# Local attention scores on eight Trainium2 cores: two heads in one zero-padded matmul, or one matmul per head

## The chip, the cores and the metric

The kernel runs on the 8 cores of one Trainium2 chip, as one program with other data on each core and no exchange between them. The metric is the device time of the slowest core in microseconds (us). TensorE multiplies, VectorE and GpSimd (POOL) and ScalarE do elementwise work, SyncE issues transfers; each engine works through its own list in order, and semaphores tie the lists together.

## The reference, cut to what matters

A sequence of 2048 tokens with 128 channels goes through a modulated attention layer and then through six layers of local attention and FFN. The part that the change touches is the scores of the local attention: 16 heads of 64 channels, windows of 32 queries that see 64 keys (their own window and the one before).

```python
def local_attention(q, k, v):
    bq = q.reshape(b, h, nw, w, d)            # w = WINDOW = 32, d = 64
    bk2, bv2 = (look(bk), look(bv))           # 64 keys a window: the one before and its own
    sim = jnp.einsum('bhwie,bhwje->bhwij', bq, bk2) * QK_SCALE
    sim = jnp.where(mask, -jnp.finfo(sim.dtype).max, sim)
    attn = jax.nn.softmax(sim, -1)
    out = jnp.einsum('bhwij,bhwje->bhwie', attn, bv2)
```

All arithmetic is float32.

## The kernel before

Each core computes its own share of the tokens (319 on the first core, 247 on each other) plus the tokens in front that the windows of the six layers look back on. A first stage of about 110 us does the modulated attention. Then come 20 tiles of 128 tokens (`TILES`, numbered `e`): for each layer, the tiles that are still needed. One of the 20 gives only keys (`KEYS_ONLY`), so 19 are "asked"; three of these keep only their upper 64 queries (`UPPER_HALF`; `blocks(e)` gives the blocks of 64 queries that are live).

A tile is a chain through all engines: projection to queries and keys (TensorE, line 495), rotation (VectorE, lines 1069 to 1080, and POOL), norms (VectorE and ScalarE), transposes of keys and queries to channels by tokens (TensorE, line 370), copies out of PSUM (ScalarE: `keys_kept`, line 792, and `queries_kept`, line 804), scores (TensorE, `scores`, line 551), mask and maxima (VectorE, lines 1139 and 1147), exponential (ScalarE, line 811), normalisation (POOL), transposes of the probabilities, values (line 576), heads (line 592), output projection (line 603), residual (VectorE, line 1163) and the FFN (lines 624 and 644, residual at line 1204, with a fix of one column at line 1210). Everything is done in two halves `h` of 8 heads.

The order of work is written out by hand: each engine has a loop over `n` in which the steps of several tiles are interleaved. `need(engine, name, e)` waits for the semaphore `name` to have counted tile `e`. On TensorE a round is: `scores(n, 1)`, key transposes, queries of the next tile, `scores(n, 0)`, windows and keys of the next tile, heads and output of the tile before, probabilities, values, FFN of the tile before with the transposes of the next tile's keys and queries among them (queries of half 1, then of half 0), and `down` last. On ScalarE `queries_kept(n - 1, 1)` stands ahead of `values_kept(n - 2, 0)` (line 823) and `shifted_input(n)` (lines 758 and 759); `queries_kept(n - 1, 0)` and `keys_kept(n - 1, 0)` follow.

After the transposes, the 128 partitions of a block of 128 columns are the 64 channels of an even head (partitions 0 to 63) and of the odd head after it (64 to 127). There are 4 such pairs `p` in a half, and 4 windows `w` in a tile. `queries_kept` writes the queries into `QTz`, which has twice the columns: for each pair and window 64 columns, 32 for the even head (rows 64 to 127 zero) and 32 for the odd one (rows 0 to 63 zero). The zeros are written once by POOL at the start. One matmul of 128 rows and 64 columns thus gives the scores of both heads for a window. The output rows are `64 * (w % 2)`, 64 of them, and windows 2 and 3 have the columns after those of 0 and 1, all in one PSUM bank per half. `QTz` is one buffer, so the copy waits for the scores of the tile before; the key buffer `KT` is one, too.

Of the kernel before, what the change touches and what calls it, by code (L numbers as in the profile page):

```python
# [18 lines left out]
ACT = mybir.ActivationFunctionType  # L19
# [3 lines left out]
P = 128  # L23
# [3 lines left out]
H, DH = 16, 64  # L27
PR = H // 2
W = 32
NK = 2 * W  # L30
# [73 lines left out]
def program(nc, x, xo, wq, bq, wk, bk, wv, bv, wqkv, qs, ks, wo, lng, lnb, w1, b1, w2, b2, c, wmod,  # L104
# [3 lines left out]
    with ctx:  # L108
        def sb(name, *shape, dt=F32):
            return ctx.enter_context(nc.sbuf_tensor(name, [P, *shape], dt))  # L110

        def sem(name):
            return ctx.enter_context(nc.semaphore(name))
# [12 lines left out]
        xa = sb("xa", PAD + OWN)  # L126
        xb = sb("xb", 1 + OWN)
        x1 = sb("x1", OWN)
        QTz = [sb("QTz%d" % i, 2 * 1024) for i in range(1)]
        KT = [sb("KT%d" % i, PR * (P + W)) for i in range(1)]  # L130
        small = sb("small", 1152)
        arena = sb("arena", 190 * P)
# [65 lines left out]
        def bank(i):  # L198
            return ps[:, BANK * i:BANK * i + BANK]
# [6 lines left out]
        trq = (bank(7), bank(5))  # L206
        sc = (bank(6), bank(4))
# [11 lines left out]
        def half_of(bufs, e, h):  # L219

            b = bufs[e % len(bufs)]
            n = b.shape[1] // 2
            return b[:, n * h:n * h + n]

        def KTh(e, h):
            return half_of(KT, e, h).rearrange("p (a t) -> p a t", a=PR // 2)
# [25 lines left out]
        S = {n: sem("p" + n) for n in names + [n + h for n in halved for h in "01"]}  # L252
# [8 lines left out]
        def need(eng, name, e):  # L261

            if e >= 0:
                eng.wait_ge(S[name], sum(1 for i in range(min(e, E - 1) + 1) if name in of_keys or i not in KEYS_ONLY))

        def live(e):
            return 0 <= e < E

        def asked(e):

            return live(e) and e not in KEYS_ONLY

        def blocks(e):

            return slice(1, 2) if e in UPPER_HALF else slice(0, 2)

        def by_block(ap, e):

            return ap.rearrange("p (a w k) -> p a w k", a=PR // 2, w=2)[:, :, blocks(e), :]
# [5 lines left out]
        def spread(ap, e):  # L285

            return per_block(ap, e)[:, :, :, None].broadcast_to([P, PR // 2, 2 - blocks(e).start, NK])

        def layer(e):
            return TILES[e][0]  # L290

        def tile(e):
            return TILES[e][1]

        def slot(e):
            return TILES[e][0] % 2
# [69 lines left out]
        def _(pe):  # L366
            mm = nc.tensor.matmul

            def tr(o, i, n=P):
                return nc.tensor.transpose(o, i, ident[0:n, 0:n])  # L370
# [4 lines left out]
            for t in range(OT):  # L375
                last = tr(b6[:, P * t:P * t + P], xtok[:, t, :])
# [4 lines left out]
            for j in range(6):  # L381
                last = mm(b7[:, j:j + 1], wmod_s[:, j * P:(j + 1) * P], silu, start=True, stop=True)
# [56 lines left out]
            for i, (s, q0, n) in enumerate(CHUNKS):  # L439
# [4 lines left out]
                o = 2 * BANK * (i % 3)  # L444
                for c0 in range(0, n, BANK):
                    w = min(BANK, n - c0)
                    last = mm(ps[:, o + c0:o + c0 + w], kT0[:, P * s:P * s + P],  # L447
                              qT0[:, OWN + q0 + c0:OWN + q0 + c0 + w], start=True, stop=True)
# [36 lines left out]
            for t in REST:  # L485
                last = tr(bank(1)[:, P * (t - 1):P * t], x1[:, P * t:P * t + P])
# [53 lines left out]
            def scores(e, h):  # L540
                if asked(e):
                    need(pe, "a_QT%d" % h, e)
                    need(pe, "a_KT%d" % h, e)
                    if h == 1:
                        need(pe, "v_kk0", e)
                    Qz = half_of(QTz, e, h).rearrange("p (a w m) -> p a w m", a=PR // 2, w=4)
                    K3 = KTh(e, h)
                    for p in range(PR // 2):
                        for w in range(2 * blocks(e).start, 4):
                            o = P * p + 64 * (w // 2)  # L550
                            last = mm(sc[h][64 * (w % 2):64 * (w % 2) + 64, o:o + 64],  # L551
                                      Qz[:, p, w, :], K3[:, p, W * w:W * w + NK], start=True, stop=True)
                    last.then_inc(S["t_sc%d" % h], 1)

            def probs_by_key(e, h):
# [93 lines left out]
            for n in range(-1, E + 1):  # L649
# [12 lines left out]
                if n == -1:  # L662
                    pe.wait_ge(v_xn2, OT)
                    for t in REST:
                        last = tr(bank(2)[:, P * (t - 1):P * t], x2n[:, t, :])
# [19 lines left out]
        def _(act):  # L685
            A = nc.scalar.activation
# [44 lines left out]
            for i, (s, q0, n) in enumerate(CHUNKS):  # L731
                act.wait_ge(v_nm, i + 1)
                d = ps[:, 2 * BANK * (i % 3):2 * BANK * (i % 3) + n]
# [61 lines left out]
            def queries_kept(e, h):  # L795

                if asked(e):
                    need(act, "t_trq%d" % h, e)
                    need(act, "t_sc%d" % h, e - len(QTz))
                    Qz = half_of(QTz, e, h).rearrange("p (a w r q) -> p a w r q", a=PR // 2, w=4, r=2)  # L800
                    q4 = trq[h].rearrange("p (a w q) -> p a w q", a=PR // 2, w=4)
                    for r in range(2):
                        w = 2 * blocks(e).start
                        last = A(Qz[DH * r:DH * r + DH, :, w:, r, :], q4[DH * r:DH * r + DH, :, w:], ACT.Copy)  # L804
                    last.then_inc(S["a_QT%d" % h], 1)

            def exponentials(e, h):
                if asked(e):
# [447 lines left out]
        @block.gpsimd  # L1256
        def _(pool):
            G = nc.gpsimd
            for q_ in QTz:
                G.memset(q_[:, :], 0.0)  # L1260
            for k_ in KT:
                G.memset(k_[:, :], 0.0)
            G.memset(epsc, LN_EPS)
            G.memset(xa[:, 0:PAD], 0.0)
            G.memset(smax, 0.0)
            G.memset(nq_x, 1.0)
            G.memset(xb[:, :], 0.0).then_inc(g_init, 1)

            def groups(ap):
                return ap.rearrange("p (h k) -> p h k", h=H // 2)  # L1270

            def scaled_tables(e):
                if live(e):
                    for name in ("v_qq0", "v_qq1", "v_kk0", "v_kk1"):
                        need(pool, name, e - 2)
                    pool.wait_ge(s_scl, 96 * (layer(e) + 1))
                    G.tensor_tensor(tabs[e % 2], tabb[:, tile(e) * 4 * DH:(tile(e) + 1) * 4 * DH],  # L1277
                                    scl[:, slot(e) * 4 * DH:(slot(e) + 1) * 4 * DH], ALU.mult)\
                        .then_inc(S["g_tab"], 1)

            def queries_rotated(e, h):
                if asked(e):
                    need(pool, "v_qq%d" % h, e)
                    q_ = half_of(qc, e, h)
                    G.tensor_tensor(q_, q_, half_of(qsn, 0, h), ALU.add).then_inc(S["g_qr%d" % h], 1)  # L1285

            def keys_rotated(e, h):
                if live(e):
                    need(pool, "v_kk%d" % h, e)
                    k_ = half_of(kc, e, h)  # L1290
                    G.tensor_tensor(k_, k_, half_of(ksn, 0, h), ALU.add).then_inc(S["g_kr%d" % h], 1)  # L1291

            def normed_queries(e, h):
                if asked(e):
                    need(pool, "v_rs", e)
                    need(pool, "g_qr%d" % h, e)
                    q_ = groups(half_of(qc, e, h))
                    G.tensor_tensor(q_, q_, rk[e % 2][:, 8 * h:8 * h + 8][:, :, None].broadcast_to([P, H // 2, DH]),  # L1298
                                    ALU.mult).then_inc(S["g_qn%d" % h], 1)

            def scores_below_max(e, h):
                if asked(e):
                    need(pool, "v_mx%d" % h, e)
                    s_ = by_block(half_of(sm, e, h), e)
                    G.tensor_tensor(s_, s_, spread(smax[:, 8 * h:8 * h + 8], e), ALU.subtract).then_inc(S["g_sub%d" % h], 1)  # L1305

            def probabilities(e, h):
                if asked(e):
                    need(pool, "v_ri%d" % h, e)
                    p_ = by_block(half_of(pr, e, h), e)  # L1310
                    G.tensor_tensor(p_, p_, spread(rinv[:, 8 * h:8 * h + 8], e), ALU.mult).then_inc(S["g_pn%d" % h], 1)  # L1311

            pool.wait_ge(t_x2T, 1)
            pool.wait_ge(s_tab, 32)
            for n in range(-1, E + 1):
                keys_rotated(n - 1, 0)
                scores_below_max(n - 1, 1)
                queries_rotated(n, 0)
                queries_rotated(n, 1)
                scores_below_max(n - 1, 0)  # L1320
                scaled_tables(n + 1)
                probabilities(n - 1, 1)
                probabilities(n - 1, 0)
                keys_rotated(n, 1)
                normed_queries(n, 1)
                normed_queries(n, 0)
# [40 lines left out]
```

## Time and profile before

| | us |
|---|---|
| three timed runs | 513.26, 513.89, 516.62 |
| median | 513.89 |
| the profiled execution, its time | 516.47 |
| its span on the slowest core (first to last instruction) | 514.7 |

| engine | busy us | share of the span | instructions |
|---|---|---|---|
| TensorE matmul | 448.8 | 87% | 3620 |
| TensorE weight load | 307.8 | 60% | 3620 |
| VectorE | 381.5 | 74% | 943 |
| ScalarE | 385.4 | 75% | 762 |
| POOL | 236.8 | 46% | 223 |

A float32 matmul of the source leaves two MATMUL records and two records of weight loads (a transpose leaves one of each). Matmuls are pipelined, so the duration of one is longer than the step from one to the next, and their ends are modelled. PE is TensorE, PEld its weight loads, DVE VectorE, ACT ScalarE, SP SyncE; "L551" is line 551. PSUM is `ps` in the rows.

### The profile page before, as it was taken

How to read it: one execution, taken by the hardware profiler on the slowest of the kernel's cores; microseconds unless marked ns; L12 is line 12 of the kernel's file. 1: busy time of each engine (PE TensorE's matmuls, PEld its weight loads, DVE VectorE, ACT ScalarE, POOL GpSimd, SP SyncE). 2: the span in 40 equal slices, each digit the busy share in tenths (PEclk: the TensorE clock that was granted, in tenths of full speed). 3: DMA queues.
4: the chain of work that ended last, by engine and by line, in shares of the span. 5: the costliest groups of instructions: out<-in, count | busy, mean ns of one | idle time of the engine just before them, and what ended most of it. 6: DMA issues, size and time to landing. Idle time of an engine off the chain costs nothing.

```text
span 514.7 us, 10963 instructions; the slowest of 8 cores (511.1 to 514.7 us)
## 1 busy us (share of the span) xinstructions
PE 448.8 (87%) x3620; PEld 307.8 (60%) x3620; DVE 381.5 (74%) x943; ACT 385.4 (75%) x762; POOL 236.8 (46%) x223
## 2 busy tenths in 40 slices
PE   3899989637799989779999999999999999998874
PEld 3354435215476766546667667677676776776763
DVE  5657774385798866688888789789888889879622
ACT  1635564134589988758999989999998999998874
POOL 2000000034765644386576576566565666646500
PEclk9988999776899999889999999999999999999995
DMA  7666000000000000600000600051002300000000
GB/s 171 169 213 201 1 1 1 0 0 0 1 6 8 2 2 2 204 10 3 2 2 8 202 10 1 2 181 37 3 1 84 123 1 1 3 1 1 3 1 15
DMA packets 21283, 21.57 MB, mean 42 GB/s; under 512 B 7278, under 2 KB 19180, under 8 KB 20332
## 3 DMA queue, kind: packets, MB, share of 16 engines
q1 hardware_dynamic: 20796, 20.41, 13.1%
q10 hardware_dynamic: 432, 0.46, 0.5%
q8 instruction: 30, 0.49, 0.4%
q14 instruction: 25, 0.20, 0.1%
HBM read 20.67 MB, written 0.20 MB: 41 GB/s over the span
## 4 chain that ended last, share of the span: by engine, by line
PE 60%; DVE 24%; issue 9%; ACT 3%; POOL 2%; DMA 1%; DVEq 1%; SPq 0%; ACTq 0%; POOLq 0%
PE ps L370 11%; PE ps L495 9%; PE ps L624 6%; PE ps L447 6%; PE ps L551 5%; PE ps L576 5%; PE ps L603 4%; PE ps L592 4%; DVE small L1094 4%; PE ps L644 3%; PE ps L458 2%; PE ps L476 2%; DVE small L1155 2%; DVE arena L1183 2%; DVE small L1087 1%
## 5 line engine op out<-in xcount | busy, mean ns | idle before, releaser
L370 PE MATMUL ps<-ident,arena 128*128 128x128 f32 x568 | 96.9, 295 | 38.9 <-DVE arena L1183 15.5
L370 PEld LDWEIGHTS ps<-ident,arena 128*128 128x128 f32 x568 | 68.1, 148 | 73.6 <-DVE arena L1183 23.4
L495 PE MATMUL ps<-wqkvb,arena 128*128 128x512 f32 x156 | 81.8, 628 | 6.3 <-issue 4.4
L1305 POOL TENSOR_TENSOR arena<-arena,small 128x512 f32<-128x512 f32 (+1 forms) x38 | 37.2, 978 | 75.9 <-DVE small L1147 75.9
L1298 POOL TENSOR_TENSOR arena<-arena,small 128x512 f32<-128x512 f32 x38 | 48.6, 1296 | 46.5 <-DVE small L1112 46.5
L1277 POOL TENSOR_TENSOR arena<-tabb,scl 128x256 f32<-128x256 f32 x20 | 14.8, 738 | 95.2 <-PE ps L370 95.2
L1285 POOL TENSOR_TENSOR arena<-arena 128x512 f32<-128x512 f32 x38 | 47.8, 1279 | 19.9 <-DVE arena L1070 19.9
L1291 POOL TENSOR_TENSOR arena<-arena 128x512 f32<-128x512 f32 x40 | 50.8, 1269 | 8.3 <-DVE arena L1080 8.3
L576 PE MATMUL ps<-arena 64*128 64x256 f32 x304 | 47.9, 441 | 2.6 <-ACT arena L817 2.3
L551 PEld LDWEIGHTS ps<-KT,QTz 128*64 128x64 f32 x1120 | 37.2, 142 | 20.5 <-ACT QTz L804 14.0
L804 ACT ACTIVATE QTz<-ps 64x512 f32<-64x512 f32 (+1 forms) x76 | 42.4, 558 | 4.9 <-PE ps L370 3.9
L551 PE MATMUL ps<-KT,QTz 128*64 128x64 f32 x1120 | 42.3, 229 | 3.6 <-ACT KT L792 2.6
L823 ACT ACTIVATE arena<-ps 128x1024 f32<-128x1024 f32 x38 | 38.7, 1019 | 2.6 <-PE ps L576 2.0
L592 PEld LDWEIGHTS ps<-arena,wqkvb 128*64 128x64 f32 x608 | 32.8, 137 | 13.0 <-issue 12.9
L1311 POOL TENSOR_TENSOR arena<-arena,small 128x512 f32<-128x512 f32 (+1 forms) x38 | 37.2, 979 | 6.3 <-DVE small L1156 6.2
L603 PE MATMUL ps<-arena,wob 128*128 128x128 f32 x304 | 39.3, 283 | 0.0
L447 PE MATMUL ps<-arena 128*128 128x512 f32 (+3 forms) x80 | 36.5, 607 | 1.8 <-ACT ps L734 1.8
L495 PEld LDWEIGHTS ps<-wqkvb,arena 128*128 128x128 f32 x156 | 25.8, 196 | 19.9 <-issue 16.9
L603 PEld LDWEIGHTS ps<-arena,wob 128*128 128x128 f32 x304 | 35.6, 192 | 3.3 <-ACT arena L829 3.3
L592 PE MATMUL ps<-arena,wqkvb 128*64 128x128 f32 x608 | 37.4, 276 | 0.0
L576 PEld LDWEIGHTS ps<-arena 64*128 64x128 f32 x304 | 29.7, 209 | 12.3 <-ACT arena L817 6.8
L624 PE MATMUL ps<-arena,w1b 128*128 128x128 f32 (+1 forms) x228 | 35.6, 298 | 1.3 <-ACT arena L845 1.3
(131 smaller groups left out, 889.8 us busy)
## 6 DMA issues: line engine op xcount, KB each, us to landing
wqkvb<-in_L_ffn_Wqkv SPq DMA_DIRECT2D x6, 1536.0 KB, 8.7
wob<-in_L_ffn_Wo SPq DMA_DIRECT2D x6, 512.0 KB, 8.6
w1b<-in_L_ffn_W SPq DMA_DIRECT2D x6, 341.0 KB, 3.3
arena<-const_own_mask SPq DMA_DIRECT2D x1, 1216.0 KB, 9.0
arena<-in_L_attn_x SPq DMA_DIRECT2D x4, 256.0 KB, 7.8
w2b<-in_L_ffn_W SPq DMA_DIRECT2D x12, 64.0 KB
tabb<-const_rotary SPq DMA_DIRECT2D x1, 512.0 KB, 9.3
arena<-in_L_wmod ACTq DMA_DIRECT2D x1, 384.0 KB, 7.2
```

Source lines behind the costliest of these rows:

```text
L370: return nc.tensor.transpose(o, i, ident[0:n, 0:n])
L447: last = mm(ps[:, o + c0:o + c0 + w], kT0[:, P * s:P * s + P], qT0[:, OWN + q0 + c0:OWN + q0 + c0 + w], start=True, stop=True)
L495: return mm(o, xs[e % 2][:, W:], wqkvb[:, w:w + 512], start=True, stop=True)
L551: last = mm(sc[h][64 * (w % 2):64 * (w % 2) + 64, o:o + 64], Qz[:, p, w, :], K3[:, p, W * w:W * w + NK], start=True, stop=True)
L576: last = mm(yp[h][:, o:o + 256].rearrange("p (a m) -> p a m", a=PR // 2), xw[e % 2][rows, P * par:P * par + P], half_of(pT, e, h)[rows, :] ...
L592: last = mm(o.rearrange("p (w q) -> p w q", w=4), wqkvb[:, w:w + DH], y4[:, :, j // 2, j % 2, :], start=True, stop=True)
L603: last = mm(op, wob[:, w:w + P], half_of(osb, e, h)[:, P * p:P * p + P], start=(h == 1 and p == 0), stop=(h == 0 and p == PR // 2 - 1))
L624: last = mm(o[0:kn, P * j:P * j + P], w1b[:, w:w + kn], xnT, start=True, stop=True)
L804: last = A(Qz[DH * r:DH * r + DH, :, w:, r, :], q4[DH * r:DH * r + DH, :, w:], ACT.Copy)
L1285: G.tensor_tensor(q_, q_, half_of(qsn, 0, h), ALU.add).then_inc(S["g_qr%d" % h], 1)
L1291: G.tensor_tensor(k_, k_, half_of(ksn, 0, h), ALU.add).then_inc(S["g_kr%d" % h], 1)
L1298: G.tensor_tensor(q_, q_, rk[e % 2][:, 8 * h:8 * h + 8][:, :, None].broadcast_to([P, H // 2, DH]), ALU.mult).then_inc(S["g_qn%d" % h], 1)
```

## The change

The queries are copied as they are, 128 partitions and half the columns, into one of two buffers `QT`. The scores of each head are a matmul of their own: 64 rows (the head's channels), 32 columns (its queries of one window) and the same 64 keys as moving columns. The output rows are the same as before: `64 * (w % 2) + 32 * r` for head `r` of the pair. The copy waits for the scores of two tiles before. The zeros and their clearing are gone.

```diff
-        QTz = [sb("QTz%d" % i, 2 * 1024) for i in range(1)]
+        QT = [sb("QT%d" % i, 1024) for i in range(2)]
...
-                    Qz = half_of(QTz, e, h).rearrange("p (a w m) -> p a w m", a=PR // 2, w=4)
+                    Q3 = half_of(QT, e, h).rearrange("p (a t) -> p a t", a=PR // 2)
                     K3 = KTh(e, h)
                     for p in range(PR // 2):
                         for w in range(2 * blocks(e).start, 4):
-                            o = P * p + 64 * (w // 2)
-                            last = mm(sc[h][64 * (w % 2):64 * (w % 2) + 64, o:o + 64],
-                                      Qz[:, p, w, :], K3[:, p, W * w:W * w + NK], start=True, stop=True)
+                            for r in range(2):
+                                ch, row, o = slice(DH * r, DH * r + DH), 64 * (w % 2) + W * r, P * p + 64 * (w // 2)
+                                last = mm(sc[h][row:row + W, o:o + 64], Q3[ch, p, W * w:W * w + W],
+                                          K3[ch, p, W * w:W * w + NK], start=True, stop=True)
                     last.then_inc(S["t_sc%d" % h], 1)
...
-                    need(act, "t_sc%d" % h, e - len(QTz))
-                    Qz = half_of(QTz, e, h).rearrange("p (a w r q) -> p a w r q", a=PR // 2, w=4, r=2)
-                    q4 = trq[h].rearrange("p (a w q) -> p a w q", a=PR // 2, w=4)
-                    for r in range(2):
-                        w = 2 * blocks(e).start
-                        last = A(Qz[DH * r:DH * r + DH, :, w:, r, :], q4[DH * r:DH * r + DH, :, w:], ACT.Copy)
-                    last.then_inc(S["a_QT%d" % h], 1)
+                    need(act, "t_sc%d" % h, e - len(QT))
+                    A(half_of(QT, e, h).rearrange("p (a w q) -> p a w q", a=PR // 2, w=2)[:, :, blocks(e), :],
+                      trq[h].rearrange("p (a w q) -> p a w q", a=PR // 2, w=2)[:, :, blocks(e), :],
+                      ACT.Copy).then_inc(S["a_QT%d" % h], 1)
...
-            for q_ in QTz:
-                G.memset(q_[:, :], 0.0)
```

## Rows read from the trace of the kernel before

**Rows 1.** Spans of the cores, with their mean granted TensorE clock: the slowest.

```profile
core 3: 514.7 us, clock 0.934
```

**Rows 2.** The page: busy time by engine, and the chain that ended last.

```profile
PE 448.8 (87%) x3620; PEld 307.8 (60%) x3620; DVE 381.5 (74%) x943; ACT 385.4 (75%) x762; POOL 236.8 (46%) x223
...
PE 60%; DVE 24%; issue 9%; ACT 3%; POOL 2%; DMA 1%; DVEq 1%; SPq 0%; ACTq 0%; POOLq 0%
```

**Rows 3.** The chain in order of time, 309.5 to 313 us: start, us, what.

```profile
309.51 0.89 PE ps L644 x6
310.40 1.08 PE ps L551 x32
311.48 0.59 PE ps L370 x4
312.07 0.88 PE ps L495 x2
```

**Rows 4.** Timeline, 308.9 to 320.3 us: start, us, engine, line, operation [idle before].

```profile
308.92 1.20 ACT L804 ACTIVATE QTz<-ps 64x512 f32<-64x512 f32 x2 [0.18 <-PE ps L370]
310.83 0.21 DVE L1210 TENSOR_SCALAR xa<-xa,small 64x1 f32<-64x1 f32 x1
311.07 0.34 ACT L758 ACTIVATE arena<-xa 64x160 f32<-64x160 f32 x1
311.53 0.69 DVE L1139 TENSOR_TENSOR arena<-ps,maskb 128x512 f32<-128x512 f32 x1 [0.49 <-PE ps L551]
312.97 0.69 DVE L1069 TENSOR_TENSOR arena<-ps,arena 128x512 f32<-128x512 f32 x1
313.75 1.15 PE L551 MATMUL ps<-KT,QTz 128*64 128x64 f32 x32
317.95 2.05 PE L603 MATMUL ps<-arena,wob 128*128 128x128 f32 x16
320.08 0.25 DVE L1163 TENSOR_TENSOR xb<-ps,xa 128x128 f32<-128x128 f32 x1
```

**Rows 5.** Windows, two periods: length, busy us by engine (records), granted clock, DMA.

```profile
310.33:329.15 18.82, 18.04 (x183) 13.36 (x182) 16.34 (x38) 17.67 (x36) 12.38 (x11) 1.00 0.01 1
329.15:347.24 18.09, 17.16 (x151) 12.44 (x151) 14.71 (x37) 16.48 (x36) 10.62 (x11) 1.00 0.41 126
```

**Rows 6.** Groups by line and form, TensorE: busy us, mean ns | idle before.

```profile
L551 PE MATMUL ps<-KT,QTz 128*64 128x64 f32 x1120 | 42.3, 229 | 3.6 <-ACT KT L792 2.6 <-ACT QTz L804 1.0
```

**Rows 7.** Windows of L551, then of L576 (matmuls, loads in flight in each).

```profile
310.32:310.35 0.02, 0.01 (x2) 0.01 (x2) 1.00 0.00 0
310.45:310.49 0.04, 0.04 (x4) 0.04 (x6) 1.00 0.00 0
310.57:310.61 0.04, 0.04 (x8) 0.04 (x6) 1.00 0.00 0
...
303.25:303.34 0.09, 0.09 (x2) 0.09 (x2) 1.00 0.00 0
303.57:303.77 0.20, 0.20 (x4) 0.18 (x2) 1.00 0.00 0
```

**Rows 8.** Groups by line and form, ScalarE.

```profile
L804 ACT ACTIVATE QTz<-ps 64x512 f32<-64x512 f32 x64 | 37.8, 591 | 4.2 <-PE ps L370 3.3
L817 ACT ACTIVATE arena<-ps 128x512 f32<-128x512 f32 x38 | 22.4, 589 | 1.9 <-PE ps L370 1.8
L778 ACT ACTIVATE arena<-ps 128x256 f32<-128x256 f32 x19 | 7.2, 380 | 0.0
L804 ACT ACTIVATE QTz<-ps 64x256 f32<-64x256 f32 x12 | 4.5, 378 | 0.7 <-PE ps L370 0.5
```

**Rows 9.** Waits (total us, times, longest), and the chain's pieces at L804.

```profile
PEld ps L551 <- ACT QTz L804: 14.0, 17, 1.9
...
119.02 0.60 ACT QTz L804
...
481.60 0.48 ACT QTz L804
```

## The prediction

> **What bounds the kernel now.** I read the spans of the cores first: core 3 is the slowest, with a mean granted clock of 0.934 [rows 1]. The profiled execution took 516.47 us outside and 514.7 us from first to last instruction, 2.6 us above the median of 513.89; I make the sum against 516.47 and carry the difference over to the median, since every term is small or is a count times a duration. Then the page: TensorE is busy for 87% of the span, VectorE for 74%, ScalarE for 75%, and the chain that ended last runs through TensorE for 60% and VectorE for 24%, through ScalarE only for 3% [rows 2]. So a microsecond on TensorE is likely to count and one on ScalarE is not. The chain in one steady tile shows it: the last mapping of the FFN, the first burst of scores, four transposes and the first two query records follow each other on TensorE with no gap, 1.08 us of it the scores [rows 3]. The timeline of the same tile shows who stands behind them. VectorE masks the scores of half 1 as soon as they are there (311.53), and its next work, the rotation of the next queries, starts at 312.97 just as TensorE delivers them. The second burst (half 0, at 313.75) is on no piece of the chain in this tile, but TensorE goes on from it without a gap to the output matmuls, which end at 320.00, and VectorE's residual, which needs them, starts at 320.08, right behind its own queue [rows 4]. Both bursts thus have at most about 0.1 us to spare before more TensorE time moves the tile.
>
> **Pass-through.** Two periods from one first burst to the next compare a tile with full bursts and one with bursts half as long: 18.82 and 18.09 us, 0.73 apart, at a clock of 1.00 in both [rows 5]. Shorter bursts there also mean shorter VectorE and ScalarE work.
>
> **The score matmuls.** A source matmul leaves two MATMUL records and two loads. The 1120 records [rows 6] are 32 full bursts (16 source matmuls, 32 records) and 6 half bursts of the three tiles that keep only their upper half; the copies of the queries come in the same ratio, 64 and 12 [rows 8]. The change makes 32 source matmuls of a full burst, 64 records: 2240 in all, each of 64 rows and 32 columns with the same 64 moving columns. What it costs hangs on how many run at once. In the burst at 310.33 the number of MATMULs begun is 4 at 310.45 and 8 at 310.57: two more every 0.06 us [rows 7]. They are the two column halves of the array, since neighbours in the loop alternate between output rows 0 to 63 and 64 to 127, and each half is on its own pace: 16 full-width records with twice the moving columns take 2.05 us [rows 4], 0.12 to 0.13 each, so one at a time. The values matmuls, 64 rows each, also begin in twos, one on each half of the rows: 2, then 4 [rows 7]. So row halves run beside each other and column halves too. After the change four neighbours lie on four separate places (rows 0 to 63 with columns 0 and 64, rows 64 to 127 with columns 32 and 96), and each place gets 16 records in a full burst, as each column half does now. If they run four at once, a burst still has 16 steps of 0.06 us and costs 1.08 us: **0**. If only two run at once, it has 32 steps: 16 x 0.06 = 0.96 us more in a full burst and 0.48 in a half one, 32 x 0.96 + 6 x 0.48 = 33.6 us on TensorE. These are the bounds, 0 and +33.6. No row shows rows and columns split together. I take the lower end, because both kinds of splitting show overlap here, and because at the start of the burst two loads and two matmuls begin within 0.02 us [rows 7], so handing out the records is quick at least for a few. The gap between the last score matmul and the next transpose stays. The trace has nothing that shortens a burst either, since the moving columns per place are unchanged. For four staggered starts instead of two I add 0.01 us per burst, 0.4 us.
>
> **The copies of the queries.** Before, 64 copies of 64 partitions x 512 take 591 ns and 12 of 64 x 256 take 378 [rows 8]. After, one copy of all 128 partitions each: a 128x512 one takes 589 ns and a 128x256 one 380, so partitions cost nothing and 32 x 0.59 + 6 x 0.38 = 21.2 us of ScalarE's 385.4 goes. What covers it: in the steady tile the copies of half 1 end at 310.12, and the burst begins at 310.33, when TensorE has finished the FFN mapping [rows 3, 4]. So finishing 0.6 us earlier only lengthens a wait. Behind it ScalarE copies the values; the copy of the next tile's input, which begins at 311.07, needs the value that VectorE writes just before that [rows 4], and waiting for it swallows the 0.6 us. The loads of the scores are put down as waiting 14.0 us for these copies [rows 9], but a load stands ready well before its matmul can run; the chain holds the second copy of a pair at only five bursts, from 0.60 us at the first to 0.48 at the last [rows 9]. Removing these gives 5 x 0.6 = 3.0 us at most, and 0 at least, where the transposes of the other half, which stand between on TensorE, end no earlier than the copy. Nothing tells the ends apart, so I take the middle, **-1.5 us**.
>
> **The second buffer.** A copy now waits for the scores two tiles back, not one. A period is 18.8 us [rows 5] and the scores follow their copy within about 2 us [rows 4], so the scores of the tile before are done some 16 us before a copy starts: the old wait cost 0 and the new one costs 0. The clearing of the zero-padded buffer goes from POOL at the start; POOL has only 2% of the chain [rows 2], and the first copies come some 100 us later: 0. No DMA and no queue order changes, and no wait is added.
>
> **Sum.** 0 + 0.4 - 1.5 = -1.1 us: 516.47 becomes 515.4, and the median 513.89 becomes **512.8 us**.
>
> **Rivals.** (a) *Two at a time.* The four places share row halves and a PSUM bank; if a score matmul starts only when the one two before it has ended, a burst takes 32 steps. For it: no row shows four at once, and the two row halves in the values matmuls write two different banks, whereas here both write one. Against it: the two column halves write one bank already. It decides from a full burst of about 1.28 us on (0.2 x 35 bursts x a pass-through of 0.9 = 6.3, less the 1.1 above, is 5.2 us). With a pass-through between 0.73 / 0.96 = 0.76 [rows 5] and 1, 33.6 us become 25.5 to 33.6, less 1.1: 538 to 546, **542 us**. The Trainium skill (TensorEngine Tiling (Array Packing), Restrictions and Gotchas) says that different row tiles cannot access one PSUM bank at the same time; by that rule this case would be the true one. No run here shows it yet, and in the values matmuls the two banks keep the rule.
>
> (b) *The feed of TensorE.* Twice as many instructions (128 loads and matmuls in a full burst) must be handed over in the same 1.08 us. Before, 64 in 1.08 us, 17 ns each, is the densest that a whole burst shows [rows 3]; whether half of that is possible is open. If 17 ns were the floor, the price is that of (a); if it is nil, 0. Halfway, +0.5 us in a full burst, 17 us on TensorE, some 15 on the end: **527 us**, with a spread from 518 to 537. The Trainium skill (TensorEngine Tiling (Array Packing), Instruction Overhead) gives a matmul about 60 cycles whatever its size. At 2.4 GHz that is an estimate of 25 ns, 64 of them 1.6 us in place of 0.93, and the total by it would be some 20 us higher. It speaks against this change, but the trace agrees with it only in that two in 0.06 us do not break it.
>
> (c) *ScalarE reaches further.* If half of the 14.0 us of [rows 9] went, the time is **506 us**. For it: ScalarE has 75%. Against: the chain has only 3% on it.
>
> **How the numbers follow.** Forecast 0.56 (own range 510 to 515), (b) 0.20, (a) 0.18, (c) 0.06. About 1% (5.1 us) is what a measurement can tell from no change: faster 0.06, within it 0.56, slower 0.38. The range leaves out (a) and the far ends of (c) and (b): 507 to 537.
>
> **What would show it.** In the profile after: 2240 score records; a full burst that takes 1.05 to 1.1 us to the next transpose (1.3 to 1.6 for (b), 2.0 for (a)); MATMULs begun rising by four in 0.06 us; 38 copies of 590 and 380 ns and ScalarE near 364 us; the steady period still 18.8 us. The prediction is wrong if the burst grows by 0.15 us or more, or if the steady period falls although the burst has not.

## The result, and the profile after

The changed kernel takes 511.87 us in the median (19 runs, 510.54 to 512.93), the kernel before 513.62 in the runs beside it. Some executions of any of these kernels show a lower granted clock on one die and take some per cent longer; all times here and below are of the others. The ratio is 0.9964, with a 95% interval from 0.9954 to 0.9974: 1.85 us less. In a second comparison it is 0.9959 (0.9945 to 0.9974). The forecast was 1.1 us less, with a range from 507 to 537.

The page of the kernel after, part 1 and the chain, beside [rows 2]:

```profile
PE 440.3 (86%) x4740; PEld 301.5 (59%) x4740; DVE 380.4 (75%) x943; ACT 360.7 (71%) x724; POOL 235.1 (46%) x222
...
PE 51%; DVE 31%; issue 11%; ACT 2%; POOL 2%; DMA 1%; DVEq 1%; SPq 0%; POOLq 0%; ACTq 0%
```

TensorE has 1120 matmul records more. That it is busy for less time than in [rows 2] is not the work of the change: the profile of [rows 2] has stretches at a granted clock of 0.81, and in a second profile of the kernel before, taken for the control below, TensorE is busy for 438.9 us, and its chain has 48% on TensorE and 30% on VectorE:

```profile
PE 438.9 (86%) x3620; PEld 301.9 (59%) x3620; DVE 380.5 (74%) x943; ACT 384.3 (75%) x762; POOL 236.7 (46%) x223
...
PE 48%; DVE 30%; issue 13%; ACT 4%; POOL 2%; DMA 2%; DVEq 1%; SPq 0%; ACTq 0%; POOLq 0%
```

VectorE is unchanged. Groups by line and form after, the score matmuls and their loads (L552) and the copy of the queries (L801), beside [rows 6] and [rows 8]:

```profile
L552 PE MATMUL ps<-KT,QT 64*32 64x64 f32 x2240 | 40.6, 223 | 1.6 <-ACT KT L793 1.6
L552 PEld LDWEIGHTS ps<-KT,QT 64*32 64x32 f32 x2240 | 34.5, 110 | 18.2 <-issue 15.6 <-ACT QT L801 0.7
...
L801 ACT ACTIVATE QT<-ps 128x512 f32<-128x512 f32 x32 | 19.1, 598 | 4.4 <-PE ps L370 4.0
...
L801 ACT ACTIVATE QT<-ps 128x256 f32<-128x256 f32 x6 | 2.3, 384 | 0.6 <-PE ps L370 0.5
```

The copies went from 42.3 to 21.4 us, 20.9 less where 21.2 was worked out. How the matmuls of a full burst begin shows in the windows of L552 after (start and end of the window, its length, matmuls and loads in flight), beside [rows 7]:

```profile
306.20:306.25 0.05, 0.05 (x4) 0.05 (x8) 1.00 0.00 0
306.28:306.30 0.02, 0.02 (x8) 0.02 (x10) 1.00 0.00 0
306.33:306.36 0.03, 0.03 (x12) 0.03 (x8) 1.00 0.00 0
306.38:306.42 0.03, 0.03 (x16) 0.03 (x8) 1.00 0.00 0
```

Before, two more were in flight every 0.06 us; now it is four more. The four places of the array do run at once, each with 16 records, and all four write one PSUM bank, on separate output rows. The chain after, around a steady tile, beside [rows 3]:

```profile
305.35 0.89 PE ps L645 x6
306.24 1.03 PE ps L552 x64
307.27 0.59 PE ps L370 x4
```

A full burst with twice the records is 1.03 us long where it was 1.08. The steady period has not followed. The same two periods after, beside [rows 5]:

```profile
306.17:324.98 18.81, 18.05 (x248) 13.22 (x247) 16.33 (x38) 16.25 (x34) 12.36 (x11) 1.00 0.00 1
324.98:343.03 18.05, 17.12 (x184) 12.31 (x183) 14.68 (x37) 15.63 (x33) 10.63 (x11) 1.00 0.43 123
```

They are 18.81 and 18.05 where they were 18.82 and 18.09. The timeline after tells why the 0.05 us does little, and where the copy's 0.6 us goes:

```profile
304.76 0.60 ACT L801 ACTIVATE QT<-ps 128x512 f32<-128x512 f32 x1 [0.18 <-PE ps L370]
305.25 1.02 ACT L821 ACTIVATE arena<-ps 128x1024 f32<-128x1024 f32 x1
...
306.67 0.21 DVE L1208 TENSOR_SCALAR xa<-xa,small 64x1 f32<-64x1 f32 x1
306.92 0.34 ACT L759 ACTIVATE arena<-xa 64x160 f32<-64x160 f32 x1 [0.65 <-DVE xa L1208]
307.26 0.33 ACT L760 ACTIVATE arena<-xa 64x160 f32<-64x160 f32 x1
```

The next tile's input (L759) waits 0.65 us for VectorE's residual, which hangs on the FFN mapping ahead of the burst and not on the burst. TensorE's next queries, at 307.69, need that input. Both savings end in this wait.

They are visible where no FFN stands between. One such place is the tile before the one that gives keys only. The timelines of TensorE there, first before, then after:

```profile
182.94 1.15 PE L551 MATMUL ps<-KT,QTz 128*64 128x64 f32 x32 [1.65 <-ACT KT L792]
```

```profile
178.60 1.10 PE L552 MATMUL ps<-KT,QT 64*32 64x64 f32 x64 [0.78 <-ACT KT L793]
```

TensorE's idle time ahead of that burst fell by 0.87 us. Little of it is kept: in the median of the eight cores the distance from the first burst of this tile to its second is 0.9 us shorter than in the second profile of the kernel before, and the distance from there to the next burst 0.7 us longer.

### The profile page after: what moved, and what is told of

It reads as the page before. It is cut to its first block, busy times and chain, and to the rows that moved or that the text cites. A ratio compares the mean times of both kernels' runs of the same rounds, so it can differ in the third digit from the quotient of the medians.

```text
span 510.2 us, 13162 instructions; the slowest of 8 cores (505.7 to 510.2 us)
## 1 busy us (share of the span) xinstructions
PE 440.3 (86%) x4740; PEld 301.5 (59%) x4740; DVE 380.4 (75%) x943; ACT 360.7 (71%) x724; POOL 235.1 (46%) x222
## 4 chain that ended last, share of the span: by engine, by line
PE 51%; DVE 31%; issue 11%; ACT 2%; POOL 2%; DMA 1%; DVEq 1%; SPq 0%; POOLq 0%; ACTq 0%
PE ps L370 11%; PE ps L625 6%; PE ps L495 6%; PE ps L577 5%; PE ps L552 5%; DVE small L1092 5%; PE ps L447 4%; PE ps L645 3%; DVE small L1153 3%; PE ps L458 2%; PE ps L476 2%; PE ps L604 2%; PE ps L593 2%; DVE arena L1067 2%; DVE arena L1137 2%
## 5 line engine op out<-in xcount | busy, mean ns | idle before, releaser
L370 PE MATMUL ps<-ident,arena 128*128 128x128 f32 x568 | 98.5, 295 | 40.7 <-DVE arena L1181 16.3
L495 PE MATMUL ps<-wqkvb,arena 128*128 128x512 f32 x156 | 80.2, 617 | 6.3 <-issue 4.4
L577 PE MATMUL ps<-arena 64*128 64x256 f32 x304 | 46.0, 428 | 4.1 <-ACT arena L815 4.0
L552 PEld LDWEIGHTS ps<-KT,QT 64*32 64x32 f32 x2240 | 34.5, 110 | 18.2 <-issue 15.6
L552 PE MATMUL ps<-KT,QT 64*32 64x64 f32 x2240 | 40.6, 223 | 1.6 <-ACT KT L793 1.6
L577 PEld LDWEIGHTS ps<-arena 64*128 64x128 f32 x304 | 28.6, 201 | 13.1 <-ACT arena L815 7.9
L1128 DVE TENSOR_TENSOR arena<-arena,small 128x512 f32<-128x512 f32 x40 | 27.7, 692 | 10.2 <-POOL arena L1287 9.5
L1192 DVE SCALAR_TENSOR_TENSOR arena<-ps,b1c,arena 128x128 f32<-128x128 f32 (+1 forms) x57 | 16.4, 343 | 25.3 <-PE ps L625 22.0
```

The source lines that it names most:

```text
L495: return mm(o, xs[e % 2][:, W:], wqkvb[:, w:w + 512], start=True, stop=True)
L552: last = mm(sc[h][row:row + W, o:o + 64], Q3[ch, p, W * w:W * w + W], K3[ch, p, W * w:W * w + NK], start=True, stop=True)
L577: last = mm(yp[h][:, o:o + 256].rearrange("p (a m) -> p a m", a=PR // 2), xw[e % 2][rows, P * par:P * par + P], half_of(pT, e, h)[rows, :] ...
```

## The experiments

Every run is compared with the kernel before on its own chip. "Burst" is a full burst up to the next transpose.

### The changed kernel again, and one buffer

> The changed kernel itself, beside its parts. Every theory: ratio 0.9964 within 0.001, full burst 1.03 us to the next transpose, four matmuls begun every 0.056 us.

0.9959 (0.9945 to 0.9974), median 511.29 us, burst 1.03. The result repeats.

```diff
-        QT = [sb("QT%d" % i, 1024) for i in range(2)]
+        QT = [sb("QT%d" % i, 1024) for i in range(1)]
```

> The changed kernel with one buffer QT in place of two. All theories: the scores of the tile before end some 16 us before the copy, so the same as the changed kernel, 0.9964 within 0.001. If the second buffer carries the gain: 1.000.

0.9945 (0.9931 to 0.9958), median 510.67, a little below the 0.9964 within 0.001 that was expected. The second buffer carries none of the gain. Whether one buffer is 0.1% better, these intervals, which overlap, do not say.

### The two parts alone

Only the matmuls changed, on the zero-padded buffer with its two copies:

```diff
-                            last = mm(sc[h][64 * (w % 2):64 * (w % 2) + 64, o:o + 64],
-                                      Qz[:, p, w, :], K3[:, p, W * w:W * w + NK], start=True, stop=True)
+                            for r in range(2):
+                                ch, row, o = slice(DH * r, DH * r + DH), 64 * (w % 2) + W * r, P * p + 64 * (w // 2)
+                                last = mm(sc[h][row:row + W, o:o + 64], Qz[ch, p, w, W * r:W * r + W],
+                                          K3[ch, p, W * w:W * w + NK], start=True, stop=True)
```

> Matmul per head, but on the zero-padded buffer as it was, with its two copies and one buffer. Theory A (both parts count): full burst 1.03 in place of 1.08 us, on the chain about once a tile, 19 x 0.05 = 0.9 us less, the copies' waits at the first tiles stay: ratio 0.998. Theory B (only the copies count): burst 1.03, ratio 1.000. Theory C (fewer array cells at work let the clock stay at full level more often): ratio 0.9965, all of the gain, and the granted clock of core 3 above 0.95 as after the change.

1.0020 (1.0005 to 1.0035). The burst is 1.03 us, yet nothing is gained. Since no theory gave that, I ran it again later:

> The variant with only the matmuls changed, once more, since 1.002 is more than any theory gave. If it is real: 1.0005 to 1.0035 again. If it was of those executions: 0.999 to 1.000.

1.0015 (0.9997 to 1.0032); by this run 1.000, theory B's number, is not ruled out. So alone the shorter burst brings no gain, and perhaps costs 0.1 to 0.2%. Its timeline shows what it meets, in the steady tile:

```profile
308.03 1.20 ACT L805 ACTIVATE QTz<-ps 64x512 f32<-64x512 f32 x2
...
309.25 0.60 ACT L793 ACTIVATE KT<-ps 128x512 f32<-128x512 f32 x1
309.99 1.10 PE L552 MATMUL ps<-KT,QTz 64*32 64x64 f32 x64
```

The copy of the keys stands behind the two query copies on ScalarE. It ends at 309.85, and the second burst starts 0.14 us later. That is the distance at which a burst follows a key copy that it was waiting for: it is also 0.14 at 182.94 and 178.60 (the key copies there end at 182.80 and 178.46), where TensorE stood idle. The start from the first burst to the second is 3.41 us, against 3.42 before the change (310.33 to 313.75) and 3.40 after it (306.17 to 309.57), so this tile shows the hold but has almost nothing to win.

Only the copies changed, with one matmul of 128 rows and 64 columns as before:

```diff
-                            for r in range(2):
-                                ch, row, o = slice(DH * r, DH * r + DH), 64 * (w % 2) + W * r, P * p + 64 * (w // 2)
-                                last = mm(sc[h][row:row + W, o:o + 64], Q3[ch, p, W * w:W * w + W],
-                                          K3[ch, p, W * w:W * w + NK], start=True, stop=True)
+                            o, c = P * p + 64 * (w // 2), W * min(w, 2)
+                            last = mm(sc[h][64 * (w % 2):64 * (w % 2) + 64, o:o + 64],
+                                      Q3[:, p, c:c + 64], K3[:, p, W * w:W * w + NK], start=True, stop=True)
```

> One copy of 128 partitions into two buffers, but one matmul of 128 rows and 64 columns per window and pair, without zeros, so that it mixes two heads and two windows (what it computes is not the scores). Theory A: burst 1.08, the waits of TensorE for the copies at the first tiles (0.28, 0.36, 0.36 us) and at the tiles without next queries (about 0.9 and 0.2) go: 1 us less, ratio 0.998. Theory B: ratio 0.9965. Theory C: ratio 1.000.

0.9979 (0.9965 to 0.9994), 1.1 us less, with bursts of 1.08 us. Theory A's number for this part is met, C's is not, and B's 0.9965 lies on the edge of the interval. The two parts do not add up: 1.0018 (the mean of the two runs) and 0.9979 would give 0.9997, and both together give 0.9964. These intervals alone hardly tell 0.9964 from 0.9979; the traces do. In a later tile, whose first burst starts at 343.44 with only the matmuls changed, at 341.28 with only the copies changed and at 343.03 with both, the key copy and the second burst on core 5 are, in this order:

```profile
346.08 0.60 ACT L793 ACTIVATE KT<-ps 128x512 f32<-128x512 f32 x1
346.83 1.10 PE L552 MATMUL ps<-KT,QTz 64*32 64x64 f32 x64
```

```profile
343.05 0.60 ACT L792 ACTIVATE KT<-ps 128x512 f32<-128x512 f32 x1
344.67 1.15 PE L551 MATMUL ps<-KT,QT 128*64 128x64 f32 x32
```

```profile
344.75 0.60 ACT L793 ACTIVATE KT<-ps 128x512 f32<-128x512 f32 x1
346.36 1.10 PE L552 MATMUL ps<-KT,QT 64*32 64x64 f32 x64
```

From the first burst to the second it is 3.39 us with either part alone, as in the control, and 3.33 with both. With two query copies the key copy ends only 0.15 us before the burst and holds it; with one it ends a whole microsecond before, and what is left is the length of TensorE's own work. Added up over the 18 asked tiles behind the first, this distance is 59.9 to 60.0 us on each core in the control, 59.7 to 59.9 with only the matmuls changed, 58.5 to 58.9 with only the copies and 57.9 to 58.3 with both. So the shorter burst is worth 0.1 us beside two copies and about 0.5 beside one.

### The short burst with two copies, in the plain buffer

```diff
-                    A(half_of(QT, e, h)...[:, :, blocks(e), :], trq[h]...[:, :, blocks(e), :], ACT.Copy)...
+                    for r in range(2):
+                        ch = slice(DH * r, DH * r + DH)
+                        last = A(half_of(QT, e, h)...[ch, :, blocks(e), :], trq[h]...[ch, :, blocks(e), :], ACT.Copy)
...
```

> The changed kernel with its copy of the queries split into two of 64 partitions, as before the change, in the plain buffers. If the length of the copy on ScalarE decides whether the shorter burst is of use: as the variant with only the matmuls changed, 513.6 to 514.4 us (ratio 1.000 to 1.002), the burst of half 0 again 0.14 us behind the copy of the keys. If the zero-padded buffer or its place does: as the changed kernel, 0.996.

1.0011 (0.9998 to 1.0024), median 513.64; the distances from first to second burst add up to 59.8 to 59.9 us. The padded buffer has no part in it. Cutting the copy in two on ScalarE is enough to lose the whole gain, that of the shorter burst included. So the parts meet on ScalarE: with two copies the second burst is held by the key copy, and with one it no longer is.

### The kernel before, as a control

The kernel before, unchanged.

> The kernel before, once more, as a control of the comparison and for a second profile of it. Ratio 1.000 within 0.001. Its first profile had stretches at a granted clock of 0.81 that no later profile shows; if they belong to the kernel before (fewer cells at work after the change), they are back, and if they were of that one execution, they are not, and the stretch from the first burst of scores to the last is 361 us.

1.000 (0.9988 to 1.0012). No stretch at 0.81 in its profile, so those are not of the kernel; they were on all eight cores of the execution of [rows 1] (22 to 70 us of each) and come back on two cores of the second profile with only the matmuls changed (18 us). Theory C falls. The first burst starts at 116.7 to 119.3 us here, at 115.5 to 119.9 after the change and at 119.6 to 121.5 in that first profile, so no gain of the first stage shows above its scatter. From the start of the first burst to that of the last, the median core has 361.5 us in the control and 359.2 after the change: the gain lies there. The variants have 360.7 and 360.9 (matmuls only), 360.3 (copies only) and 360.7 (short burst, two copies).

Part of it is lost again behind the last burst. From its start to the end of the core it takes 30.8 us in the control (median core), 31.7 after the change in both profiles, 31.7 with only the copies changed, 32.6 and 32.3 with only the matmuls, and 31.9 with two copies. Two things make the difference. TensorE's granted clock falls to 0.50, the lower of its two levels, in the last tile, in a stretch where TensorE runs little but two single transposes. In the control it falls 22.5 to 23.3 us behind the start of the last burst, after the change after 20.5 to 21.9, and the first FFN mapping there takes 2.1 to 2.8 us on the eight cores of the control and 2.9 on all of them after the change. The first row is the control (core 5), the second the kernel with only the matmuls changed (core 1):

```profile
503.06 2.09 PE L624 MATMUL ps<-arena,w1b 128*128 128x128 f32 x12 [0.64 <-ACT arena L845]
```

```profile
500.65 2.90 PE L625 MATMUL ps<-arena,w1b 128*128 128x128 f32 x12 [0.64 <-ACT arena L846]
507.06 0.47 PE L370 MATMUL ps<-ident,x 128*128 128x128 f32 x1 [0.41 <-DVE x L1219]
```

The second is the end itself. This core ends 4.6 us after the start of that last transpose, and the view of the transfers from there to the end has one of instructions:

```profile
q8 instruction: 1, 0.02, 2.1%
```

The kernels with one matmul per pair of heads have 30 of these transfers, those with one per head 38, or 39 where the last comes before the end. In the nine profiles of the kernels up to here, every core with a 39th takes 4.0 to 4.7 us from the start of the last transpose to the end and every core without it 2.6 to 2.8. It is on five and on three of eight cores with only the matmuls changed, on four with two copies, and on one, two and three in the profiles of the changed kernel, its repeat and its one buffer. That the core waits for this transfer is not shown by a row, but no core breaks the rule. So twice as many instructions cost something after all, at the end of the kernel, and as the time is that of the slowest core, one such core is enough. In the profile of the changed kernel above the core with the 39th is the slowest of the eight.

### Neighbours on two places, and on one

Heads as the outer loop, then each place by itself:

```diff
-                    for p in range(PR // 2):
-                        for w in range(2 * blocks(e).start, 4):
-                            for r in range(2):
+                    for r in range(2):
+                        for p in range(PR // 2):
+                            for w in range(2 * blocks(e).start, 4):
```

> The changed kernel with the heads r as the outer loop: all matmuls on rows 0 to 63 first, then all on rows 64 to 127, so that neighbours lie on two places instead of four. If the four places work side by side and neighbours decide: 32 steps of 0.056 us, a full burst of 1.9 us, 0.9 more, on 35 bursts 31 us of TensorE, and with a pass-through of 0.76 to 1, 24 to 31 us longer than the changed kernel (535 to 543 us). If TensorE looks far enough ahead to fill the other places: no change.

```diff
+                    for r, c in ((0, 0), (1, 0), (0, 1), (1, 1)):
+                        for p in range(PR // 2):
+                            for w in range(2 * blocks(e).start + c, 4, 2):
```

> The changed kernel with each of the four places worked off before the next. Side by side with neighbours deciding: 64 steps of 0.056 us, a full burst of 3.7 us, 2.7 more, 94 us of TensorE, 70 to 94 us longer (580 to 605 us). With look-ahead over a whole burst: no change.

533.21 us (ratio 1.038, 1.0342 to 1.0418) with a burst of 1.72 us, and 583.04 us (one execution) with one of 3.11. The timeline of TensorE of the first, then of the second, has the same 64 records as after:

```profile
317.46 1.79 PE L552 MATMUL ps<-KT,QT 64*32 64x64 f32 x64
319.18 0.66 PE L370 MATMUL ps<-ident,arena 128*128 128x128 f32 x4
```

```profile
322.34 3.18 PE L552 MATMUL ps<-KT,QT 64*32 64x64 f32 x64
325.45 0.66 PE L370 MATMUL ps<-ident,arena 128*128 128x128 f32 x4
```

The same matmuls in another order cost three times the burst, so it is the neighbours' places that make the change free. The first adds 32 x 0.69 + 6 x 0.25 = 23.6 us to TensorE and 21.9 to the time (533.2 less 511.3), the second 32 x 2.08 + 6 x 0.74 = 71.0 and 71.7. A longer burst passes on 93% to all of its length. Both bursts are shorter than the 1.9 and 3.7 us that were expected, and the first time lies below its range of 535 to 543. The trace tells why: where the loop goes over from one place to the next, in the first variant from 0.70 to 0.86 us behind the start of the burst, matmuls of both begin in turn at twice the pace. Between these points the step is 0.056 us, for two in the first variant and for one in the second.

### A shorter burst still

Half of the moving columns; the second half of the keys is left out.

```diff
-                                last = mm(sc[h][row:row + W, o:o + 64], Q3[ch, p, W * w:W * w + W],
-                                          K3[ch, p, W * w:W * w + NK], start=True, stop=True)
+                                last = mm(sc[h][row:row + W, o:o + W], Q3[ch, p, W * w:W * w + W],
+                                          K3[ch, p, W * w:W * w + W], start=True, stop=True)
```

> The score matmuls with 32 moving columns in place of 64 (the second half of the keys is left out, so the scores are incomplete). With no floor: a step for four of about 0.03 us, the burst 0.6 us, 0.43 less; with VectorE then setting half 0, 0.43 x 17.5 = 7.5 us less at least, up to 15 (497 to 505 us). With a floor of the feed at 7 ns an instruction: the step stays 0.056 us, time as the changed kernel. With a floor per matmul of 25 ns: 64 x 25 ns, a burst of 1.7 us, slower.

0.9858 (0.9822 to 0.9895), median 506.67, burst 0.69 us. From the first matmul to the last it is 0.56 us, 8.9 ns for each of 64, four in 0.032 to 0.034. Neither floor exists at this size. From 511.3 the time fell by 4.6 us (5.2 by the ratios, give or take 2), for 35 x 0.34 = 11.9 us less on TensorE: a shorter burst passes on some two fifths. The expectation of 7.5 to 15 us was too high.

### Twice as many instructions

Every score matmul twice, first in the order of the change, then with the heads outside:

```diff
-                            for r in range(2):
+                            for r in (0, 1, 0, 1):
```

> Every score matmul of the changed kernel issued twice, over the same output: 128 records and 128 loads in a full burst. If nothing bounds the feed of TensorE at this pace: 32 steps of 0.056 us, burst 1.93 us, 0.9 more, 24 to 31 us longer (535 to 543 us). If a stock of ready instructions carried the burst of 64 and the feed is slower than 7 ns an instruction: later steps longer than 0.056 us, the burst above 2.2 us.

577.53 us (ratio 1.1288, 1.1212 to 1.1364), some 35 us above the highest time that was expected with no bound on the feed. The timeline of TensorE:

```profile
309.38 1.97 PE L552 MATMUL ps<-KT,QT 64*32 64x64 f32 x119
313.34 0.42 PE L552 MATMUL ps<-KT,QT 64*32 64x64 f32 x9 [1.99 <-issue]
313.69 0.66 PE L370 MATMUL ps<-ident,arena 128*128 128x128 f32 x4
314.18 1.88 PE L495 MATMUL ps<-wqkvb,arena 128*128 128x512 f32 x4
315.99 1.75 PE L552 MATMUL ps<-KT,QT 64*32 64x64 f32 x109
320.62 0.52 PE L552 MATMUL ps<-KT,QT 64*32 64x64 f32 x19 [2.88 <-issue]
```

The pace stays at four in 0.056 us almost up to the 119th or 109th record, with 120 and 109 loads, 239 and 218 instructions. Here TensorE then stands still for 2 to 3 us with nothing that holds it, and goes on. The page counts 25.1 us of such idle time at this line. Its row of instruction transfers, first of the kernel after, then of this one:

```profile
q8 instruction: 39, 0.64, 0.5%
```

```profile
q8 instruction: 56, 0.92, 0.7%
```

TensorE has 14427 records in this run (matmuls, loads and those of its sequencer) and 9947 in the kernel after, which is 258 and 255 for each of these packets of 16 KB. The place of the stops says the same with more force. Between the two stops above lie 126 matmuls, 125 loads and 5 records of the sequencer, 256 in all, and every stop inside a burst (16 to 19 on a core) is 256 records, or a whole multiple of 256, behind the one before, at the same places of the program on all eight cores. So it is not the length of the run in one burst that brings a stop, but the point where one block of 256 instructions ends and the next has to be there; at 7 ns an instruction it often is not. That the stop is a wait for this packet is inferred from its place. The stops (22 to 29 us on a core) and the longer bursts (32 x 0.92 + 6 x 0.47 = 32 us) make some 57 of the 66 us above the changed kernel. The last run asks whether a slower pace avoids it:

```diff
+                    for r in range(2):
+                        for p in range(PR // 2):
+                            for w in [v + i for v in range(2 * blocks(e).start, 4, 2) for i in (0, 1, 0, 1)]:
```

> Every score matmul twice and the heads as the outer loop: as many instructions in a full burst (256) as in the variant with doubled matmuls, but on two places at a time, so that they go out at about 12 ns each and not 7. If TensorE stopped there because its stock of instructions (about 240) was used up faster than blocks of 256 come in (one every 3.6 us, 14 ns an instruction): stops of under 0.5 us, a full burst of 3.3 us, 2.3 more on 35 bursts, 76 to 81 us longer than the changed kernel, 587 to 592. If each run past 240 instructions costs a stop of 1 to 3 us whatever the pace: 30 to 60 us more than that, above 615.

613.27 us, one execution. One full burst, its 128 records and loads going out in 3.5 us:

```profile
308.92 3.58 PE L552 MATMUL ps<-KT,QT 64*32 64x64 f32 x128
312.43 0.44 PE L370 MATMUL ps<-ident,arena 128*128 128x128 f32 x2
```

This burst has no stop, and over the execution the page counts 7.1 us of them at this line, not 25.1:

```profile
L552 PE MATMUL ps<-KT,QT 64*32 64x64 f32 x4480 | 133.5, 223 | 8.9 <-issue 7.1
```

So pace matters: the slowest core stops at 5 block ends, where the run before had 16 to 19. But the stops that are left are not all under 0.5 us, as the expectation had it: two of these five take 4.5 and 3.0 us, and all five again lie at the block ends. Both numbers of the time were missed: the burst is 3.5 us and not 3.3, which is 2.5 x 35 = 87 us, the stops make 7 more, and 8 of the 102 us above the changed kernel stay unexplained.

## Why the prediction came out as it did

**What bounds the kernel**: as put for the steady tile. The FFN mapping, the burst and the next queries still follow each other on TensorE, and ScalarE's 24.7 us less brought 2. TensorE's 60% of the chain was read from an execution with stretches at 0.81; in the second profile of the same kernel it is 48%.

**Four at once, cost 0** (forecast): the four places run side by side, and a burst did not grow. But the term was mis-sized, in sign too: 0.05 us less a burst and not 0.01 more. The burst takes 0.88 us from its first to its last matmul where it was 0.93; the wait for the first, narrower loads is shorter, and the steps are 0.056 us and not 0.058. "The trace has nothing that shortens a burst" was the sentence that failed: the narrower load (a mean record of 110 ns, 142 before) was not weighed. That it is the reason fits the wait for the first step (0.080 us, 0.107 before) and is not shown by a run of its own.

**The copies, -1.5 us**: -1.1 alone (0.9979, from 0.3 to 1.8 us). The saving on ScalarE was met, the steady tile hides it in the place that was named, and the waits that went are those at the tiles without an FFN ahead. What I had not seen is that the steady tile had a second place with nothing to spare: the burst of half 0, 0.14 us behind the copy of the keys. There the copies decide whether a shorter burst is of use. This gives about 0.5 us in the traces, of the difference of 0.9 us between copies alone (1.1) and the mean of the two comparisons of the whole (2.0), which is itself no larger than its interval; the forecast had no term for it.

**Pass-through**: 0.76 to 1 was asked of a longer burst, and 0.93 and 1.01 were measured. For a shorter one it is about 0.4; the two tiles of [rows 5] also differ in VectorE's and ScalarE's work.

**The second buffer, 0**: shown with one buffer.

**Rival (a), two at a time**: fell. Its price was somewhat high: the loop that makes two at a time true has a burst 0.69 us longer, not 0.96, and costs 22 us, not 25.5 to 33.6. The Trainium skill (TensorEngine Tiling (Array Packing), Restrictions and Gotchas) says that different row tiles cannot access the same PSUM bank simultaneously. The trace does not agree for this layout: matmuls of both row halves are in flight at once on one bank, on separate output rows, at full pace.

**Rival (b), the feed**: fell at this size. The 25 ns a matmul that follow as an estimate from the Trainium skill (TensorEngine Tiling (Array Packing), Instruction Overhead) are not there: matmuls with 32 moving columns on four places come 8.9 ns apart. The mechanism exists all the same, at twice the instructions. No burst of the changed kernel has a stop; with the burst doubled, the ends of the blocks of 256 instructions cost 22 to 29 us on a core. The changed kernel pays for its instructions only at the end, on the cores with a 39th transfer.

**Rival (c), ScalarE further**: fell. The 14.0 us of load waits for the copies became 0.7, but most of them only changed their name. Before, the row of the loads reads:

```profile
L551 PEld LDWEIGHTS ps<-KT,QTz 128*64 128x64 f32 x1120 | 37.2, 142 | 20.5 <-ACT QTz L804 14.0 <-issue 4.5
```

All idle time ahead of these loads fell from 20.5 to 18.2 us, that put down to "issue" rose from 4.5 to 15.6, and the time fell by 1.85.

Both measured parts being small, the sum was near for partly the wrong reason: -1.5 and +0.4 stood for about -1.1 and -0.9. That the near hit of the sum is in part luck also shows in what the forecast left out, the 0.9 us lost behind the last burst. This loss is also why the matmuls alone are, if anything, slower than the kernel before: the stretch from first to last burst in their two profiles is 0.5 to 0.8 us shorter, and what follows it 1.4 to 1.8 us longer. What stays open is why the clock falls sooner in the last tile, and why the 39th transfer comes before the end on some cores and not on others.

## What to carry to other kernels

Zero padding that packs two small contractions into one full matmul buys nothing on TensorE when neighbours in the loop can be laid on different row and column places: ask first which place each matmul has, then in which order they are issued. A saving of 0.05 us can be worth nothing alone and something beside another saving, if one engine's queue stands right behind the other's; measure them alone and together. Where a gain and its stretch of the trace do not agree, look behind the last tile too, and on every core. Lengthening and shortening the same piece of work are two different numbers.

## What the runs showed of the hardware that was not expected

Four float32 matmuls of 64 rows and 32 columns run at once on one PSUM bank, on separate output rows, four begun in 0.056 us with 64 moving columns and in 0.032 to 0.034 us with 32. In order of issue by place, the same 64 records take 3.11 us and not 1.03. TensorE can be starved of instructions: with 256 of them in a burst at 7 ns each it stopped for 0.3 to 4.2 us, always at a whole multiple of 256 instructions from the stop before, and at half that pace the stops at the line fell from 25.1 to 7.1 us in all. The transfers of instructions also reach the end of a kernel: cores with one more of them, the 39th, end 4.0 to 4.7 us after their last transpose, the others 2.6 to 2.8.
